# First block of a fused transformer kernel: a new order of loads, stores and fetches, token means on ScalarE, and the v sums inside the score pairs

## The diff under test

- SyncE: xT of sequence 0 and the qkv weights are loaded first, the natural x of all sequences and other weights after the stores and fetches of the first four units. The fetch of unit u + 3 is issued at step 0 of unit u, not after the shift rows of step 1.
- The q and k tasks move from steps 0 and 2 of their units to steps 0 and 1; gather, inverse and scale move too.
- The sums over v are issued after the second of the four pairs, not after the fourth.
- The token means are made by ScalarE with 16 accumulating copies; the memory set-up of the stacks moves from VectorE to GpSimd; VectorE makes its cuts before the rest of its set-up.
- Not shown: the body of vector1_setup, which holds the lines taken out of vector1 except those for the stacks, small changes of memory layout, and renumbered semaphore counts in later blocks.

```diff
@@ -108,15 +108,15 @@
         if k + 1 < SEQS:
             for h in (0, 1):
                 for side in (0, 1):
-                    at[4 * k + 2 * h, 2 * side].append(("qk", 2 * k + 2 + h, side))
+                    at[4 * k + 2 * h, side].append(("qk", 2 * k + 2 + h, side))
             for t, step in enumerate(((4 * k + 1, 0), (4 * k + 1, 2), (4 * k + 1, 3), (4 * k + 3, 1))):
                 at[step].append(("v", k + 1, t))
         if k:
             b = k - 1
-            at[4 * k, 1].append(("gather", b, 0))
-            at[4 * k, 3].append(("inverse", b, 0))
-            at[4 * k + 1, 2].append(("scale", b, 0))
-            at[4 * k + 1, 3].append(("scale", b, 1))
+            at[4 * k, 0].append(("gather", b, 0))
+            at[4 * k + 1, 1].append(("inverse", b, 0))
+            at[4 * k + 2, 0].append(("scale", b, 0))
+            at[4 * k + 2, 1].append(("scale", b, 1))
             for t, step in enumerate(((4 * k + 2, 3), (4 * k + 3, 0), (4 * k + 3, 2), (4 * k + 3, 3))):
                 at[step].append(("proj", b, t))
             at[4 * k + 3, 3].append(("norm", b, 0))
@@ -130,12 +130,12 @@
 GATE_IN, GATE_OUT = (1, 2, 3, 4, 5, 6, 8, 12, 14), (2, 3, 4, 5, 6, 7, 9, 13, 15)
-EARLY1 = [("qk", 0, 0), ("qk", 0, 1), ("v", 0, 0), ("v", 0, 1), ("v", 0, 2), ("v", 0, 3), ("qk", 1, 0), ("qk", 1, 1)]
+EARLY1 = [("qk", 0, 0), ("qk", 0, 1), ("qk", 1, 0), ("qk", 1, 1), ("v", 0, 0), ("v", 0, 1), ("v", 0, 2), ("v", 0, 3)]
 MISC = ("qk", "v", "shift", "gate", "slot", "proj", "turn0", "turn1")
 class Block1:
-    SEMS = ["a_made_v", "a_made_p", "a_setup", "a_max", "a_exp", "a_av", "a_shift", "a_qk", "a_v", "a_proj", "a_put0", "a_put1", "a_gate", "a_e", "a_whole", "a_vr",
+    SEMS = ["a_made_p", "a_setup", "a_max", "a_exp", "a_av", "a_shift", "a_qk", "a_v", "a_proj", "a_put0", "a_put1", "a_gate", "a_e", "a_whole", "a_vr",
             "a_rows", "a_xTa", "a_m", "a_prep", "a_out", "a_scale", "a_x", "a_xTd", "a_cutv", "a_cutp", "a_gated", "a_inv", "a_stat", "a_rstd", "a_norm", "a_bias",
             "a_dve", "a_pool", "a_st0", "a_st1", "a_fetch0", "a_fetch1", "a_fetch2", "a_fetch3", "a_shl0", "a_shl1", "a_shl2", "a_shl3", "a_sho0", "a_sho1",
             "a_den_s", "a_den_l", "a_inv_s", "a_inv_l"]
@@ -220,8 +220,8 @@
                         w.wait_ge("a_e", k - 1)
                     e.matmul(self.psum[:, 3 + k % 2], stack[:, 1, j, t * P:(t + 1) * P], stack[:, 0, j, :],
                              start=True, stop=True).then_inc(s["a_exp"], 1)
-            if before is not None:
-                self.tensor1_values(e, w, *before)
+                if j == 1 and before is not None:
+                    self.tensor1_values(e, w, *before)
             before = (u, t) if u >= 0 else None
             if t == 1 and 0 <= u + 1 < UNITS:
                 self.tensor1_task(e, w, "shift", u + 1, 0)
@@ -260,12 +260,12 @@
         if kind == "qk":
             b, c = divmod(unit, 2)
             w.wait_ge("l_wqkv", 16)
-            w.wait_ge("x%d" % b, 32)
+            w.wait_ge("x%d" % b, 16)
             for k in range(CHUNKS):
                 i = e.matmul(bank, self.w1qkv[:, k, index, c * P:(c + 1) * P], self.xT[:, b, k, 1:], start=k == 0, stop=k == 1)
             i.then_inc(s["a_qk"], 1)
         elif kind == "v":
-            w.wait_ge("x%d" % unit, 32)
+            w.wait_ge("x%d" % unit, 16)
             for k in range(CHUNKS):
                 i = e.matmul(bank[:, 0:CH], self.xT[:, unit, k, 1 + index * P:1 + (index + 1) * P], self.w1qkv[:, k, 2], start=k == 0, stop=k == 1)
             i.then_inc(s["a_v"], 1)
@@ -311,6 +311,7 @@
         ax, hid, phi, psi, dev, sq, rs, pg, psi2 = self.g_area
         qk = ax
         w.wait_ge("a_gated", GATE_IN[k])
+        w.wait_ge("l_small", 16)
         if k == 0:
             w.wait_ge("l_wqk", 16)
             for h in range(H1):
@@ -395,6 +396,13 @@
         elif kind == "gate":
             ax, hid, phi, psi, dev, sq, rs, pg, psi2 = self.g_area
             if index == 0:
+                for b in range(SEQS):
+                    w.wait_ge("x%d" % b, 16)
+                    for c in range(CHUNKS):
+                        n = 2 * b + c
+                        spare = self.ex[n // 4][:, n % 4] if n < 12 else split(self.sums[0], 4, TOKENS)[:, n % 4]
+                        i = e.activation(spare, self.xT[:, b, c, 1:], ACT.Copy, scale=1.0 / TOKENS, accum_out=self.g_mean[:, c, b:b + 1])
+                i.then_inc(s["a_gated"], 1)
                 w.wait_ge("a_gate", 1)
                 e.activation(ax[0:32], bank[0:32, 0:P], ACT.Copy).then_inc(s["a_gated"], 1)
             elif index == 1:
@@ -413,30 +421,12 @@
         s, S = self.s, self.S
         own = self.own1 = Chain(s["a_dve"])
         w.wait_ge("l_keep", 16)
-        w.wait_ge("l_small", 16)
+        e.tensor_scalar(self.alpha, S("a_alpha"), HD1 ** -0.5 / 0.72, None, ALU.mult).then_inc(s["a_setup"], 1)
         e.tensor_copy(self.ident16, self.ident).then_inc(own.up(), 1)
-        e.tensor_scalar(self.alpha, S("a_alpha"), HD1 ** -0.5 / 0.72, None, ALU.mult).then_inc(s["a_setup"], 1)
-        beta, rest = self.beta16, self.brest
-        e.tensor_copy(beta[:, 0], S("a_beta")).then_inc(own.up(), 1)
-        w.wait_ge(own.sem, own.n)
-        e.tensor_tensor(rest[:, 0], S("a_beta"), beta[:, 0], ALU.subtract).then_inc(own.up(), 1)
-        w.wait_ge(own.sem, own.n)
-        e.tensor_copy(beta[:, 1], rest[:, 0]).then_inc(own.up(), 1)
-        w.wait_ge(own.sem, own.n)
-        e.tensor_tensor(rest[:, 1], rest[:, 0], beta[:, 1], ALU.subtract).then_inc(own.up(), 1)
-        w.wait_ge(own.sem, own.n)
-        e.tensor_copy(beta[:, 2], rest[:, 1]).then_inc(own.up(), 1)
-        for n in range(4):
-            stack = self.stack[n]
-            e.memset(stack[STACK:P, 0:UNIT * TOKENS // 2], 0.0).then_inc(s["a_made_v"], 1)
-            e.tensor_copy(split(stack.bitcast(BF16), 2, UNIT * TOKENS)[STACK:P, 1],
-                          S("ones5")[STACK:P].to_broadcast([P - STACK, UNIT * TOKENS])).then_inc(s["a_made_v"], 1)
-        w.wait_ge(own.sem, own.n)
-        w.wait_ge("a_made_p", 6)
-        for g in range(4):
-            for n in range(3):
-                e.tensor_copy(self.shift16[g][:, :, 2 + n], repeated(beta[:, n, 4 * g:4 * g + 4], TILES)).then_inc(own.up(), 1)
-        for task in EARLY1:
+        for task in EARLY1[:2]:
+            self.vector1_task(e, w, *task)
+        self.vector1_setup(e, w)
+        for task in EARLY1[2:]:
             self.vector1_task(e, w, *task)
         before = None
         for u, t in self.steps1():
@@ -460,6 +450,24 @@
                 self.vector2_slot(e, w, unit)
             else:
                 self.vector1_task(e, w, kind, unit, index)
+
+    def vector1_setup(self, e, w):
...
@@ -544,14 +552,7 @@
     def vector1_gate(self, e, w, k, bank):
         s, S, own, gated = self.s, self.S, self.own1, self.s["a_gated"]
         ax, hid, phi, psi, dev, sq, rs, pg, psi2 = self.g_area
-        if k == 0:
-            for b in range(SEQS):
-                w.wait_ge("x%d" % b, 32)
-                e.tensor_reduce(self.g_mean[:, :, b], self.xT[:, b, :, 1:], AX.X, ALU.add).then_inc(own.up(), 1)
-            w.wait_ge(own.sem, own.n)
-            e.tensor_scalar(self.g_flat, self.g_flat, 1.0 / TOKENS, None, ALU.mult).then_inc(gated, 1)
-            return
-        if k == 1:
+        if k < 2:
             return
         w.wait_ge("a_gate", k + 1)
         if k == 2:
@@ -590,6 +591,15 @@
             e.memset(self.values[n], 1.0).then_inc(s["a_made_p"], 1)
         for g in range(4):
             e.memset(self.shift16[g], 0.0).then_inc(s["a_made_p"], 1)
+        w.wait_ge("l_keep", 16)
+        for n in range(4):
+            stack = self.stack[n]
+            w.wait_ge("a_made_p", 6 + 2 * n)
+            e.memset(stack[STACK:P, 0:UNIT * TOKENS // 2], 0.0).then_inc(s["a_made_p"], 1)
+            w.wait_ge("a_made_p", 7 + 2 * n)
+            e.tensor_copy(split(stack.bitcast(BF16), 2, UNIT * TOKENS)[STACK:P, 1],
+                          self.S("ones5")[STACK:P].to_broadcast([P - STACK, UNIT * TOKENS])).then_inc(s["a_made_p"], 1)
+        w.wait_ge("a_made_p", 14)
         for task in EARLY1:
             self.gpsimd1_task(e, w, *task)
         for u, t in self.steps1():
@@ -606,7 +616,7 @@
         if kind == "qk" and unit >= 2:
             self.cut1(e, w, own, s["a_cutp"], unit, index)
         elif kind == "v" and index == 0:
-            w.wait_ge("x%d" % unit, 32)
+            w.wait_ge("n%d" % unit, 16)
             w.wait_ge("l_small", 16)
             e.tensor_tensor(self.x_nat[:, unit], self.x_nat[:, unit], repeated(self.S("a_bproj"), TILES), ALU.add).then_inc(s["a_bias"], 1)
         elif kind == "gather":
@@ -633,31 +643,52 @@
     def sync1(self, e, w):
         s, n_before = self.s, 0
-        for task in EARLY1:
-            self.sync1_task(e, w, *task)
-        for u in range(4):
-            self.fetch1(e, w, u)
+        self.load1(e, "x", 1, 2, 3)
```

(78 more changed lines are left out.)

## The program it belongs to

```python
qkv = (x @ Wqkv).reshape(Bx, Nx, 3, H, HD).transpose(2, 0, 3, 1, 4)
q, k, v = (qkv[0], qkv[1], qkv[2])
attn = jnp.einsum('bhnd,bhmd->bhnm', q, k) * (SCALE / TEMPERATURE)
attn = attn * alpha[None, :, None, None] + beta[None, :, None, None]
attn = jax.nn.softmax(attn, axis=-1) * gamma[None, :, None, None]
qk = jnp.concatenate([q.mean(-2), k.mean(-2)], -1).reshape(Bx * H, KA_IN)
...   # a small network over qk (the "gate") gives phi and psi
terms = phi * psi * temp_scale * mixing[:, None, None]
ka = jnp.transpose(terms, (1, 0, 2)).reshape(Bx, H, 1, HD)
enhanced_v = v * (1.0 + ka)
out = jnp.einsum('bhnm,bhmd->bhnd', attn, enhanced_v)
out = out.transpose(0, 2, 1, 3).reshape(Bx, Nx, Cx)
return out @ Wproj + bproj          # then x = layernorm(x + this)
```

## The kernel as it stood

| | before |
|---|---|
| median of 3 runs | 2674.26 us (2671.24 to 2681.14) |
| profiled execution, its own time | 2680.05 us |
| profiled execution, span | 2678.1 us |
| granted TensorE clock over the span | 0.956 of full speed |
| PE / DVE / ACT / POOL busy | 90% / 61% / 46% / 27% |

### One profiled run, no edit

How to read it: one execution, slowest core, us unless ns; L and a number is a source line. 1 busy time by engine, 2 the same in 40 slices (tenths; PEclk the granted TensorE clock), 3 DMA queues, 4 the chain that set the end, 5 groups by cost and what they waited for, 6 DMA issues and landing times.

```text
span 2678.1 us, 39615 instructions
## 1 busy us (share of the span) xinstructions
PE 2404.8 (90%) x14896; PEld 1401.3 (52%) x14896; DVE 1640.3 (61%) x4283; ACT 1235.1 (46%) x2758; POOL 713.7 (27%) x707
## 2 busy tenths in 40 slices
PE   4789998999879889887689999999999999999996
PEld 1223333333354267666355666666666666666664
DVE  5656667667451055665676667666676677676653
ACT  0455555455421134111366566565556655565530
POOL 1121223231011032111433333323332333333310
PEclk7789999999999989998899999999999999999998
DMA  8132333232413912000000000000000100000001
GB/s 280 39 102 75 105 104 114 81 103 82 145 71 131 421 79 80 17 17 17 26 5 5 2 5 5 5 5 2 28 13 12 42 10 19 5 21 21 19 21 33
DMA packets 70941, 158.38 MB, mean 59 GB/s; under 512 B 6320, under 2 KB 48416, under 8 KB 63168
## 3 DMA queue, kind: packets, MB, share of 16 engines
q1 hardware_dynamic: 68448, 146.68, 15.8%
q0 software_dynamic: 2304, 9.18, 1.5%
HBM read 116.52 MB, written 35.13 MB: 57 GB/s over the span
## 4 chain that ended last, share of the span: by engine, by line
PE 70%; DVE 13%; DMA 6%; ACT 3%; issue 3%; POOL 3%; SPq 1%; POOLq 0%; DVEq 0%; ACTq 0%
PE banks L1788 8%; PE banks L1766 6%; PE banks L1663 6%; PE banks L1675 4%; PE banks L245 4%; PE banks L221 4%; PE banks L213 3%; PE banks L1737 3%; PE banks L1706 3%; PE banks L1748 3%; DMA arena<-stacks 2%; PE banks L1294 2%; PE banks L1721 2%; PE banks L265 2%; DVE arena L2257 2%
## 5 line engine op out<-in xcount | busy, mean ns | idle before, releaser
L449 DVE TENSOR_REDUCE arena<-banks 128x1 f32<-128x512 f32 x512 | 318.1, 682 | 118.9 <-PE banks L213 118.8
L353 ACT ACTIVATE arena<-banks 128x512 f32<-128x512 f32 x512 | 279.4, 595 | 141.6 <-PE banks L221 139.6
L1788 PE MATMUL banks<-arena 128*128 128x512 f32 x640 | 293.3, 594 | 6.1 <-DVE arena L1993 6.1
L1859 ACT ACTIVATE arena<-arena 128x256 f32<-128x256 f32 (+1 forms) x512 | 286.3, 562 | 2.5 <-DVE arena L1957 2.1
L2060 POOL TENSOR_TENSOR arena<-arena 128x512 f32<-128x512 f32 x128 | 162.6, 1271 | 445.1 <-DVE arena L1977 445.1
L213 PE MATMUL banks<-arena 96*128 96x512 bf16 x512 | 207.0, 407 | 56.0 <-DMA arena<-stacks 37.8
L1663 PE MATMUL banks<-arena 128*128 128x512 f32 x512 | 246.9, 606 | 5.0 <-DVE arena L1977 4.2
L1951 DVE CUSTOM_DVE_ANT_0 arena<-banks,arena 128x256 f32<-128x256 f32 (+1 forms) x512 | 169.2, 386 | 83.1 <-PE banks L1706 83.0
L221 PE MATMUL banks<-arena 128*128 128x512 bf16 x512 | 201.5, 396 | 15.6 <-ACT arena L353 10.4
L1788 PEld LDWEIGHTS banks<-arena 128*128 128x128 f32 x640 | 117.7, 190 | 138.3 <-issue 126.9
L2056 POOL TENSOR_TENSOR arena<-arena 128x16 f32<-128x16 f32 x64 | 187.5, 2930 | 5.4
(11 more groups left out here) (290 smaller groups left out, 4374.3 us busy)
## 6 DMA issues: line engine op xcount, KB each, us to landing
arena<-in_e_W SPq DMA_DIRECT2D x32, 1024.0 KB, 12.4
arena<-stacks SPq DMA_DIRECT2D x64, 384.0 KB, 4.4
arena<-in_e_Wg SPq DMA_DIRECT2D x16, 1024.0 KB, 14.7
stacks<-arena SPq DMA_DIRECT2D x32, 384.0 KB, 2.6
stacks<-arena SPq DMA_DIRECT2D x32, 256.0 KB, 3.1
arena<-dens POOLq DMA_DIRECT2D x32, 256.0 KB, 4.6
arena<-in_xT SPq DMA_DIRECT2D x8, 512.0 KB, 10.6
arena<-in_x SPq DMA_DIRECT2D x8, 512.0 KB, 9.9
```

Source lines behind the costliest of these rows:

```text
L353: e.activation(ex[:, j], self.psum[:, 3 + k % 2], ACT.Exp).then_inc(s["a_e"], 1)
L449: e.tensor_reduce(mx[:, t, j:j + 1], self.psum[:, k % 3], AX.X, ALU.max, negate=True).then_inc(s["a_m"], 1)
L1788: i = e.matmul(bank, weights[:, c], self.hT[:, c], start=c == 0, stop=c == 1)
L1859: k = e.activation(pr[:, h, at:], pr[:, h, at:], ACT.Exp, bias=mx[:, h:h + 1], scale=rn[:, h:h + 1], accum_out=den[:, h:h + 1])
```

## Timing with the edit

Faster: a run takes 3.0% less time than it did.

The changed kernel took 2598.15 us (median of 4 runs, 2593.03 to 2599.37) against 2676.63 us (median of 4) for the kernel before: a ratio of 0.9704, 95% interval 0.968 to 0.9728, or 78.5 us less.

A forecast was written before the change was run, and what follows sets the result against it. The first block, about 720 us, was taken as bound by the order of TensorE's work. Start 20, steps 45, fetches 15 and clock 10 us made 2674 - 90 = 2584 us, with 2555 to 2625 in 8 of 10 cases.

The forecast's parts named there:

- Step gain: First block, 128 steps: v sums between the pairs let VectorE and ScalarE empty banks, 0.35 us a step, minus 45 us.
- Start: Before gate task 0: stores behind about half the loads, first score at 28 us; row at 80.39 near 60, minus 20 us.
- The means: At the start: token means still stall TensorE; 16 ScalarE passes take at least 11.5 us, against 9.10 us on VectorE.
- Fetches: First block: TensorE's 13 waits for a fetch, 17.3 us, mostly go as fetches start half a unit earlier; minus 15 us.
- Clock: Granted TensorE clock, 0.956 over the span: fewer stalls give some of it back, estimated at minus 10 us.
- The rival: Early fetch waits for uncut stores, TensorE stalls 4 us in 32 units, early gain lost: about 2700 us; slower, chance 0.03.

## Review

### Why the prediction was right, and where its sum was off

The prediction was 2584 us (2555 to 2625), faster; measured were 2598.15 us against 2676.63 (ratio 0.9704, 0.968 to 0.9728). It forecast 90 us less and 78.5 came.

**The main cause.** The largest part is the place of the sums over v. With these alone put back behind the fourth score pair, the changed kernel took 2646.11 us, 48 us more. In each step TensorE makes four pairs of score matmuls, one of a pair into one of three banks that VectorE empties, the other into one of two that ScalarE empties. Run in a row, the third pair already finds its bank full. So it was in the kernel before (timeline of TensorE; the third pair of a step, whose second matmul waits for ScalarE):

```profile
260.77 0.38 PE L213 MATMUL banks<-arena 96*128 96x512 bf16 x1
261.33 0.39 PE L221 MATMUL banks<-arena 128*128 128x512 bf16 x1 [0.18 <-ACT arena L353]
```

With the v sums (about 1.06 us of TensorE's work, added up in a bank of their own) behind the second pair, VectorE and ScalarE catch up meanwhile. A plain step (one side task) fell from 4.92 to 4.57 us. With the sums behind the third pair instead it was 4.78 us and the kernel took 2622.40 us, which a mere change of order somewhere in the step would not explain. The Trainium skill says in "PSUM — Partial Sum Buffer", section "Engine vs sequencer instructions", that matmuls start and complete in program order. The trace agrees: with the sums back, v sums that need nothing from VectorE stood behind a fourth pair that waited 2.09 us for it.

**Step gain, forecast 45 us** (0.35 us in each of 128 steps). Right in mechanism, and near in size (48) once the rest of the change is in; on the kernel before, the same edit alone brought only 31 us (2643.57 against 2674.57). Nor was it 0.35 us in every step: steps without a side task stayed at 3.10 us, and one step in each sequence fell from 7.13 to 4.57 us, where VectorE makes the LayerNorm statistics ahead of its maxima. The prediction did not name that step, and that the total came out near 45 is in part luck.

**Start, forecast 20 us** (stores ahead of half of the loads; the means on ScalarE stay a stall). Right: the first score matmul behind the gate's first task came at 61.3 instead of 80.4 us. The first score matmul of all came at 31.98 us, not at the forecast 28. The means stayed a stall as said, 10.51 us of idle TensorE against 9.92 before. The 16 accumulating ScalarE passes, which are copies, took 0.61 us each, 9.8 us, not the 11.5 us or more that the prediction took from a pass of 0.72 us, which was an exponential with a bias. With the new start alone the kernel took 2648.16 us, 26 us under before, 6 more than forecast: about 20 of them are the trace's start and 3 shorter waits for fetches; the granted clock, too, was a little less short of full speed (25 us against 31, worked out as below). Which part of the new start brings what was not tried.

**Fetches, forecast 15 us.** The waits of TensorE for a fetch did go, from 17.3 us to none. The changed kernel with the old order of fetches and side tasks took 2616.82 us, 19 us more. But that gain is not one that stands beside the others: with the v sums behind the fourth pair the same change of order was worth 2 us (2648.16 against 2646.11). Two things move against each other here. Faster steps make the old fetch late more often: its waits rose to about 28 us when the v sums were between the pairs and the order was old (28.3 and 27.7 us in two such kernels). And the new steps of the side tasks cost time of their own, as told below.

**Clock, forecast 10 us.** The granted clock was lower behind stalls. In the kernel before, the stretches around a 3.77 us wait for a fetch and around a 2.10 us wait for VectorE (length, busy, then granted clock as the third number from the end) were:

```profile
182.00:190.00 8.00, 7.88 (x40) 2.51 (x39) 4.67 (x8) 5.11 (x10) 4.58 (x6) 1.00 0.39 117
190.00:194.40 4.40, 0.63 (x9) 0.02 (x1) 2.45 (x6) 0.25 (x1) 2.50 (x4) 0.94 0.90 266
194.40:198.00 3.60, 3.60 (x12) 1.08 (x16) 2.48 (x4) 1.79 (x3) 2.19 (x5) 0.50 0.67 214
```

```profile
252.40:254.90 2.50, 0.43 (x2) 0.10 (x1) 2.29 (x13) 1.09 (x3) 1.19 (x2) 1.00 0.00 0
254.90:257.40 2.50, 2.44 (x10) 0.31 (x10) 1.79 (x3) 0.60 (x1) 0.12 (x1) 0.58 0.01 3
```

A granted clock of 0.50 is the lower of the two levels, 1.2 GHz. In the 3.6 us behind the fetch neighbouring matmuls of a pair start 0.43 us apart, and 0.22 us apart at full clock: this time comes on top of the wait. The share of the clock that was not granted, added up over the steps behind the start in windows of 1 us, is 31 us before and 9 us after; it is 26 us with the old order of fetches and side tasks, and 23 us with the sums put back, where from 228 us on one stretch at the lower level follows the wait for VectorE of about 2.1 us in each sequence. These sums are an estimate of the most that the clock can have cost; by them it can have given back up to 22 us, so the forecast 10 us may have been too little. This time lies behind the stalls that went, so it is part of the 48 and the 19 us above and comes on top of neither. The Trainium skill, "TensorE: Matmul & The Clock Gate", section "HAM oscillation — how this bites in real kernels", describes waits for DMA between bursts of matmuls after which each burst starts at the lower clock. The trace agrees for the wait for a fetch: 0.50 behind it.

**Where the sum was off.** It had no term for what the new steps of the side tasks cost, and it added gains that depend on each other. Steps, fetches and clock were forecast at 70 us; behind the new start they brought 50 (2648.16 to 2598.15 us), and the start brought 26 instead of 20, which hid part of the miss. With q or k tasks in neighbouring steps, two or three side tasks meet in one step and queue for one bank, 7:

```profile
437.99 0.40 PE L276 MATMUL banks<-arena 128*32 128x128 bf16 x4
439.25 0.66 PE L290 MATMUL banks<-arena 128*128 128x128 f32 x4 [0.86 <-ACT arena L360]
440.69 1.99 PE L265 MATMUL banks<-arena 128*128 128x512 f32 x4 [0.78 <-DVE arena L521]
```

(the changed kernel's timeline; each waits for the copy out of the bank). The two pairs of steps that hold them took 10.57 and 9.13 us, and 9.26 and 7.84 us with the tasks at their old steps: 2.6 us in each of seven sequences, about 18 us, more than the 11.5 us by which the forecast was too good. 10.0 us of it are waits of the q and k tasks for bank 7, of which none is left with the tasks at their old steps. Yet putting the tasks back did not win it: the kernel took 2611.96 us, as VectorE then waited 22.8 us for the broadcasts of the softmax denominators, which were in flight together with the early fetch.

**The rival** (the early fetch makes the queue wait for stores not yet cut, and TensorE stalls 4 us in each of 32 units, about 2700 us) did not show: in its steps in the changed kernel TensorE's matmuls waited neither for a fetch nor for the shift rows. Its price was too low as well: 128 us of stalls on top of the forecast 2584, with the 20 us of the start lost, is 2732 us.

### What to carry to other kernels

Work that waits for no bank belongs between groups that wait for one, not behind them: count how many groups the banks hold, and put it there. After a gain of that kind look again at the transfers that used to be in time, since faster steps made the old fetches late (17.3 to about 28 us of waits), and measure two parts together before adding them up. Moving a transfer earlier is priced with what else then runs on the DMA engines.

### What the runs showed of the hardware

- The granted clock was at 0.58 on average in the 2.5 us behind an idle time of 2.10 us, and at 0.50 in the 3.6 us behind one of 3.77 us.
- A chain of accumulating ScalarE copies over 128x512 fp32 in SBUF went at 0.61 us a pass, with the accumulator reads (0.18 us) overlapping the next pass. An accumulating exponential of that size, with a bias, took 0.72 us.
- With the side tasks at their old steps and the early fetch, four 256 KB broadcasts issued from 244.66 us on, with a fetch of 768 KB issued at 245.22 us, landed 3.8 to 9.3 us after their issue. The median landing of all 28 such broadcasts was 5.8 us in that kernel, and 4.6 us both in the changed kernel and with the fetch put back as well.
